# Dump rows of the filler tiles used in halves, shorter tail fills, and the channel mix ahead of the router's normalization

**Profile.** One profiled execution on the slowest core, in us unless ns is written; L12 is line 12 of the kernel. 1 busy time (PEld: TensorE's weight loads), 2 busy tenths in 40 slices (PEclk: granted clock), 3 DMA queues, 4 the chain that ended last, 5 costly groups with the idle time before them and its releaser, 6 DMA issues. The chain is left out here.

```text
span 1488.1 us, 28330 instructions
## 1 busy us (share of the span) xinstructions
PE 1252.8 (84%) x7756; PEld 1005.4 (68%) x7756; DVE 1102.5 (74%) x3322; ACT 792.3 (53%) x1259; POOL 885.5 (60%) x705
## 2 busy tenths in 40 slices
PE   3656689888829999999897599999649999998894
PEld 1434357666618888888887266666528888888884
DVE  5999958888846776677787369988646677667883
ACT  5656447666504444444554399999214444445552
POOL 4666415777753666665556317777635676665674
PEclk9788899999959999999999799999769999999998
DMA  5000001222254766667786212222255676668783
GB/s 158 1 0 0 1 1 44 64 64 64 68 172 119 150 149 146 140 136 174 184 201 134 64 29 80 77 71 64 64 173 134 147 150 149 146 136 188 187 213 66
DMA packets 140446, 160.20 MB, mean 108 GB/s; under 512 B 28338, under 2 KB 103346, under 8 KB 140340
## 3 DMA queue, kind: packets, MB, share of 16 engines
q1 hardware_dynamic: 89380, 119.11, 27.3%
q0 software_dynamic: 49088, 35.95, 16.4%
q10 hardware_dynamic: 1872, 3.91, 0.7%
HBM read 109.73 MB, written 49.17 MB: 107 GB/s over the span
## 5 line engine op out<-in xcount | busy, mean ns | idle before, releaser
L1269 ACT ACTIVATE experts_gelu<-bank,b_bg 128x512 f32<-128x512 f32 (+1 forms) x376 | 217.9, 583 | 372.3 <-PE bank L1212 369.4
L1187 POOL DMA_INDIRECT residual_rows<-experts_y_tm,experts_places x142 | 232.2, 1635 | 158.9 <-DMA residual_rows<-experts_y_tm,experts_places 58.2
L1187 POOL DMA_INDIRECT out<-experts_y_tm,experts_places x142 | 230.0, 1620 | 158.3 <-DMA out<-experts_y_tm,experts_places 58.9
L1210 PE MATMUL bank<-experts_x_high,experts_w_up_high 128*128 128x512 f32 (+1 forms) x752 | 272.3, 362 | 5.5 <-DVE experts_hidden L1304 4.8
L1237 PE MATMUL bank<-w_down,experts_hidden 128*128 128x128 f32 x2272 | 269.5, 275 | 1.6 <-issue 1.6
L1237 PEld LDWEIGHTS bank<-w_down,experts_hidden 128*128 128x128 f32 x2272 | 265.5, 192 | 5.6 <-issue 1.9
L1212 PE MATMUL bank<-experts_x_high,experts_w_up_low 128*128 128x512 f32 (+1 forms) x752 | 255.7, 340 | 0.0
L1211 PE MATMUL bank<-experts_x_low,experts_w_up_high 128*128 128x512 f32 (+1 forms) x752 | 254.9, 339 | 0.0
L1304 DVE SCALAR_TENSOR_TENSOR experts_hidden<-bank,b_bg,experts_gelu 128x512 f32<-128x512 f32 (+1 forms) x376 | 222.6, 617 | 42.4 <-ACT experts_gelu L1269 32.3
L1210 PEld LDWEIGHTS bank<-experts_x_high,experts_w_up_high 128*128 128x128 f32 x752 | 142.2, 189 | 24.2 <-DVE experts_hidden L1304 6.1
L1212 PEld LDWEIGHTS bank<-experts_x_high,experts_w_up_low 128*128 128x128 f32 x752 | 142.2, 189 | 17.5
(11 more groups left out here) (298 smaller groups left out, 2390.4 us busy)
## 6 DMA issues: line engine op xcount, KB each, us to landing
w_up<-in_moe_up SPq DMA_DIRECT2D x94, 512.0 KB
w_down<-in_moe_down SPq DMA_DIRECT2D x94, 320.0 KB, 2.9
x_tm<-expert_rows_in SPq DMA_DIRECT2D x48, 264.0 KB, 4.1
x_tm<-expert_rows_in SPq DMA_DIRECT2D x46, 132.0 KB, 4.0
residual<-in_x SPq DMA_DIRECT2D x16, 256.0 KB, 2.9
residual_rows<-residual SPq DMA_DIRECT2D x16, 256.0 KB, 2.3
residual<-residual_rows SPq DMA_DIRECT2D x16, 256.0 KB, 3.1
out<-residual SPq DMA_DIRECT2D x16, 256.0 KB, 2.4
```

The lines of the kernel that those rows point to most:

```text
L1187: pool.indirect_dma_start(res, bass.IndirectOffsetOnAxis(ap=ids[q][:, j:j + 1], axis=0), yt[q][:, j, :], None, compute_op=ALU.add).then_in ...
L1210: pe.matmul(out, lh, rh, start=True, stop=False)
L1269: act.activation(gl[c % 2][:, 0:n * P], psG[c % 2][:, 0:n * P], ACT.Gelu, bias=bu[b][:, HID + c:HID + c + 1]).then_inc(gelu_done, 1)
```

**Old kernel.**

| what | value |
|---|---|
| median of three runs | 1491.84 us |
| profiled execution, its own time | 1489.89 us |
| profiled execution, span | 1488.1 us |
| PE busy | 1252.8 us, 84% |
| VectorE (DVE) busy | 1102.5 us, 74% |
| ScalarE (ACT) busy | 792.3 us, 53% |
| GpSimd (POOL) busy | 885.5 us, 60% |

**Reference program.**

```python
x = x + attn_a(layernorm(x))     # RWKV: time mix, then channel mix
x = x + moe(layernorm(x))
x = x + attn_b(layernorm(x))     # linear attention with softplus features, 16 heads
x = x + moe(layernorm(x))        # the same weights

# channel mix, x of shape (16, 512, 128); x is layer-normed before it
xm = x * time_mix + xm1 * (1 - time_mix) + xc * combined_mix   # xm1, xc: rows shifted by one token
k  = square(relu(xm @ Fk.T))                                   # 128 -> 512
x  = x + sigmoid(xm @ Fr.T) * (k @ Fv.T)

# moe: softmax over 8 experts, the two largest probabilities are the gates
for e in range(8):
    y   = gelu(x @ wg[e].T + bg[e]) * (x @ w1[e].T + b1[e])    # 128 -> 512
    acc = acc + (y @ w2[e].T + b2[e]) * gate[:, e]
```

**Patch.** Four things. In the channel mix VectorE's mix of the shifted rows (lag 2) stands ahead of the router's normalization (lag 4) in each step. The tail fills write 256 rows instead of 512 (the first two of the four row blocks of the filler tile). The filler tiles of odd number read the second half of the 512 dummy rows, those of even number the first, and only a change of expert, the first filler among them, makes a tile wait for the tile just before it. The dummy block is filled once, in the channel mix, and not again in the attention.

```diff
             route.begin(dve)
-            unrolled(SEQS, (5, route.place(dve)), (4, route.normalize(dve)), (2, mix), (0, stats), (0, aggregate),
+            unrolled(SEQS, (5, route.place(dve)), (2, mix), (4, route.normalize(dve)), (0, stats), (0, aggregate),
                      (3, update), (4, route.rank(dve)), (3, route.stats(dve)))
...
         link(dve.tensor_tensor(self.change[:, 0, 1:], trow[0:1, 1, 1:], trow[0:1, 1, 0:XTILES - 1], ALU.not_equal))
-        link(dve.scalar_tensor_tensor(self.change[:, 0, :], trow[0:1, 1, :], float(E), self.change[:, 0, :], ALU.is_ge, ALU.max))
...
-        dve.tensor_scalar(m.tile_row[:], trow[0:1, 0, :], float(DUMMY), None, ALU.add)
+        link(dve.scalar_tensor_tensor(self.change[:, 1, :], trow[0:1, 1, :], float(E), m.const[0:1, C_HALF:C_HALF + XTILES], ALU.is_ge, ALU.mult))
+        dve.scalar_tensor_tensor(m.tile_row[:], trow[0:1, 0, :], float(DUMMY), self.change[:, 1, :], ALU.add, ALU.add)
...
-            rows = self.xs[bass.ds(r, ROWS), :].rearrange("(p r) d -> p (r d)", p=P)
-            eng.dma_start(rows, self.m.filler[:].rearrange("p r d -> p (r d)")).then_inc(self.filled, 16)
+            rows = self.xs[bass.ds(r, ROWS // 2), :].rearrange("(p r) d -> p r d", p=P)
+            eng.dma_start(rows, self.m.filler[:, 0:T4 // 2, :]).then_inc(self.filled, 16)
...
             route.fill_tails(act, range(E // 2, E))
-            route.fill_dummy(act)
...
+    c[:, C_HALF:C_HALF + XTILES] = [t % 2 * (ROWS // 2) for t in range(XTILES)]
```

More of the change, by code:

```diff
@@ L49 @@
 C_STEP = C_LANDED + XTILES
-NCONST = C_STEP + XTILES
+C_HALF = C_STEP + XTILES
+NCONST = C_HALF + XTILES
 TOKENS = TILES * P
@@ L662, in _ @@
             feed.begin(sp, route)
-            route.all_filled(sp)
+            route.all_filled(sp, E + 1)
             sp.wait_ge(stored, SEQS * 16)
@@ L1058, in fill_dummy, with all_filled @@
         eng.dma_start(rows, self.m.filler[:].rearrange("p r d -> p (r d)")).then_inc(self.filled, 16)
-    def all_filled(self, eng):
-        eng.wait_ge(self.filled, (E + 1) * 16)
+    def all_filled(self, eng, blocks):
+        eng.wait_ge(self.filled, blocks * 16)
 class Feed:
@@ L1078, in rows_of_tile @@
     def rows_of_tile(self, sp, i, n):
-        r = sp.value_load(self.m.tile_row[0:1, bass.ds(i, 1)], min_val=0, max_val=DUMMY)
+        r = sp.value_load(self.m.tile_row[0:1, bass.ds(i, 1)], min_val=0, max_val=DUMMY + ROWS - n * P)
         return self.xs[bass.ds(r, n * P), :].rearrange("(p r) d -> p r d", p=P)
@@ L1532, in _ @@
             feed.begin(sp, route)
-            route.all_filled(sp)
+            route.all_filled(sp, E)
             sp.wait_ge(stored, SEQS * 16)
```

**Estimate beforehand.** The prediction took VectorE, at work most of the time, to bound the channel mix, and GpSimd's successive indirect stores the expert ends. 8 + 4.4 + 7.2 = 19.6 us off 1491.84 gave 1472 us, range 1461 to 1483.

**After the run.** Run time went down by 0.59%.

The changed kernel takes 1483.88 us (median of 10 runs, 1476.48 to 1489.09) beside 1493.01 us for the kernel before on the same chips: a ratio of 0.9941, 95% interval 0.9918 to 0.9964, so 0.6% faster, 8.8 us (5.4 to 12.2). The forecast of 1472 us asked for 19.6 us, more than twice that; of its range from 1461 to 1483, the measured time lies just above the upper end.

The account below looks back on a forecast made before the run.

Parts of the forecast that it names:

- The expert ends: Ends of both expert stages: last filler stores' idle gaps fall to 0.30 us, saving 4.4 us and 7.2 us.
- The bound of 8.6 us: Second expert end: from VectorE's last product to the last tile's store, at most 8.6 us can be had.
- The channel mix: Channel mix: mix passes cover most of VectorE's 12.1 us wait for GpSimd's reciprocal deviation, saving 8 us.
- a risk of 28 us: Channel mix: normalization behind the mix comes late for router's transposes and ranking, about 2 us in 14 steps, giving 1508 us.
- The fills: Shorter tail fills: they run while VectorE plans, so they were given nothing.

**Why the forecast's direction was right and its size was not.**

**The main cause.** The kernel became faster because the filler tiles at the end of each expert stage no longer wait for one another: with the dump rows used in halves in turn, and the order of VectorE and the fills left as before, it takes 1483.4 us beside 1492.7 us (ratio 0.9940, interval 0.9916 to 0.9964), as much as the whole change (0.9941). The reorder in the channel mix, from which 8 us were expected, brought nothing.

**The expert ends, right.** The forecast took the idle times of 2.4 to 3.1 us ahead of five filler stores down to 0.30 us: 4.4 us in the first stage and 7.2 us in the second. From the first filler's store to the last the traces show 14.6 us turned into 10.55 and 20.2 into 13.0, so 4.0 and 7.2 us less. The first filler still waits, as forecast (2.56 and 3.16 us). The bound of 8.6 us, the time from VectorE's last product to the last tile's first store, was not reached: 1.9 us of it are left (1467.6 to 1469.5 us). The traced 11.2 us are inside the interval of the timed gain, 5.4 to 12.2 us.

**The channel mix, wrong.** The step that failed was that VectorE's 12.1 us of waits for GpSimd's reciprocal deviation (one GpSimd instruction in each step, a power) could be worked off by putting the two mix passes there, for 8 us of gain. With that reorder alone the kernel takes 1493.12 us beside 1492.7 us, ratio 1.0012 (0.9991 to 1.0033), and the channel mix 184.1 us instead of 185.1. VectorE waited because GpSimd is hardly ever free. In a step of 12.83 us before, GpSimd's power takes 1.67 us and a product 0.20 us, and eight sends of rows to the experts' lists take 10.73 us with the issue times of mostly 0.30 us ahead of them; 0.15 us were left ahead of the next power. In the eleven steps from 251.2 to 392.4 us that makes 1.7 us, and as long as GpSimd's instructions take as long as they do, no order of VectorE can win more. With the mix put ahead, VectorE makes what the power needs sooner, the power starts when the last send is over, and VectorE waits for it again: 8.8 us of wait were left. Two runs show it from both sides. A third pass of 0.75 us on VectorE, whose output nobody reads, in each step of the changed kernel left the channel mix at 183.5 us (184.3 without it) and filled the wait, 9.9 us down to 1.2. A power on half of its columns, 1.04 us instead of 1.97, shortened it to 174.9 us. TensorE, the busiest engine of the stage (167.1 of 188 us), was not the limit either: its work is the same with the shorter power, and the step fell from 12.72 to 11.90 us.

Two other things that the forecast named did happen, and neither moved the time. TensorE's up-projection got its operand sooner: its waits for the mix from 190 to 400 us fell from 11.0 us to 1.0. And the normalization came late for the router's transposes, which the forecast had as a risk of 28 us: TensorE waited 17.7 us for it in 14 waits instead of 0.3 us in two, and GpSimd's last power still came 192.1 us after the first residual update, as before.

Busy shares pointed the other way. From 222 to 410 us before, VectorE is busy for 156.2 of 188 us and GpSimd for 134.7, since the issue times ahead of the sends are not counted as busy. What gave GpSimd away was the kind of its idle time: 36.0 us ahead of its sends in that stretch, all of it "issue". Its 22.6 us of waits for VectorE lie, but for 0.4 us, in the two steps ahead of the first sends (11.53 us before the power at 225.82 us and 10.70 before the one at 238.43). The Trainium skill, in "Perfetto Trace Analysis", section "What 'DMA-bound' means", names this case: the queue of the engine that issues the DMAs is solid with their slices, which is the making of descriptors and not the moving of data. The trace agrees in that GpSimd issues sends for most of a step, 0.96 us each with 0.30 us of issue time ahead, eight times; that the 0.96 us are the making of descriptors no run here shows. By the Trainium skill, "Perfetto Trace Analysis", section "Identifying the Most-Contended Engine", which goes by the highest occupancy, one would look at VectorE ahead of GpSimd in this stage; here the measurement decides, and the pass of work added on VectorE shows that VectorE does not set the step.

**The fills, right.** The shorter fills were given nothing. The halves alone, with the long fills and the second dummy fill, gain as much as the whole change, within the intervals given.

**What to carry to other kernels.**

An engine's wait is worth something only if that engine, and not the one waited for, sets the pace: before a reorder is priced, look at whether the releaser has any idle time of its own in one whole step, and count issue times as work. That idle time, here 0.15 us of 12.83, is the most that such a reorder can bring in a step. A chain of stores that only wait for each other because they share a scratch target is cheap to loosen, and its gain can be read off the idle times, as long as the producer of their data is ahead. When an engine's role is in doubt, add a pass of work to it that nobody reads: if the stage keeps its length, it was not the limit.

**What the runs showed of the hardware.**

A GpSimd instruction that begins while VectorE is inside a pass with two operands in SBUF takes longer, and the reorder moved that cost from one of GpSimd's instructions to another. In one step of the channel mix before, the second mix pass (293.19 to 293.94 us) was under way when GpSimd's second send began at 293.51 us, and the send took 1.26 us instead of 0.96. After, it is the power that begins in a mix pass, at 291.05 us, and it takes 1.98 us instead of 1.67. The two mix passes, before and then after:

```profile
293.19 0.75 DVE L594 SCALAR_TENSOR_TENSOR cmix_x_mixed<-cmix_x_fm,cmix_coefficients,cmix_x_mixed 64x512 f32<-64x512 f32 x1
290.75 0.74 DVE L592 SCALAR_TENSOR_TENSOR cmix_x_mixed<-cmix_x_fm,cmix_coefficients,cmix_x_mixed 128x512 f32<-128x512 f32 x1
```

In sums from 222 to 410 us, GpSimd's lines before and then after (count, busy us, mean ns, idle before):

```profile
L812 POOL DMA_INDIRECT expert_rows_in<-cmix_r_normed,cmix_slot_lists x108 | 108.6, 1006 | 36.0 <-issue 36.0
L546 POOL TENSOR_TENSOR cmix_both_rstd<-cmix_both_var_eps,minus_half 128x8 f32<-128x8 f32 (+1 forms) x15 | 23.7, 1583 | 24.0 <-DVE cmix_both_var_eps L841 22.6
```

```profile
L813 POOL DMA_INDIRECT expert_rows_in<-cmix_r_normed,cmix_slot_lists x108 | 106.0, 981 | 35.8 <-issue 32.5 <-DVE cmix_both_var_eps L842 3.3
L547 POOL TENSOR_TENSOR cmix_both_rstd<-cmix_both_var_eps,minus_half 128x8 f32<-128x8 f32 (+1 forms) x15 | 27.4, 1824 | 23.2 <-DVE cmix_both_var_eps L842 22.9
```

The sends became 2.6 us shorter and the powers 3.7 us longer. What is lost follows from what the pass had still to go. The send had 0.43 us of the pass ahead of it and took 0.30 us longer; the power had 0.44 us and took 0.31 us longer. From 235 to 392 us in the traces of all six kernels, 97 sends, powers and products of GpSimd begin with more than 0.15 us of such a pass to go (a mix pass, the residual update or the added pass), and 91 of them take longer than elsewhere by what was left of it less 0.10 to 0.15 us. Four of the six others begin within 0.01 us of the pass and lose nothing. Beside VectorE's passes of 0.68 us that have one of their two operands in PSUM, nothing is lost: 73 of GpSimd's instructions begin inside one, and none takes over 0.01 us longer.

The Trainium skill, in "SBUF — State Buffer", section "SBUF: two separate sides", says that VectorE and GpSimd share a pair of ports, that an operation of VectorE with two SBUF inputs takes it against one of GpSimd that reads SBUF, and that whichever starts first keeps it for the whole instruction. The trace agrees where VectorE starts first, but for the 0.13 us. It does not where GpSimd starts first: in the kernel with the added pass the power begins at 290.48 us, 0.47 us ahead of the mix pass (290.95 us), and takes 1.67 us again, and the mix pass beside it takes 0.75 us, as it does without. That the loss is one of ports, no run here shows; that it hangs on where VectorE's operands lie is what the 91 and the 73 instructions show.
